# Five stacked units in the ring, projections a step earlier, weights loaded by stages, and half of the band masks added by VectorE

## The chip, the cores and the metric

The kernel runs on one core of a Trainium2 chip. The metric is device time in microseconds (us) of one execution. A profiled execution gives a trace of every instruction on the core's engines: PE (TensorE; PEld are its weight loads), DVE (VectorE), ACT (ScalarE), POOL (GpSimd) and SP (SyncE, which issues most DMAs).

## The reference

A model of four layers works on `x` of 8 batches, 256 tokens and 128 features. Each layer is an attention to `ctx_1024` and then a feed-forward part, both added to `x` through a gate, with a layer norm ahead. Layers 0 and 3 are banded attentions with 16 heads of 8 features:

```python
scores = jnp.einsum('bhqd,bhkd->bhqk', q, k) / np.sqrt(D_HEAD)
local = jnp.abs(idx[:, None] - idx[None, :]) <= WINDOW // 2
scores = jnp.where(local[None, None, :, :], scores, -jnp.inf)
attn = jax.nn.softmax(scores, axis=-1)
ctx = jnp.einsum('bhqk,bhkd->bhqd', attn, v)
```

Layer 1 has a wide attention with 16 heads of 64 features, layer 2 an attention with rotated keys and queries and 16 heads of 8. The feed-forward parts are three mixtures of 8 experts (layers 0, 2 and 3) and one with ternary weights (layer 1).

## The kernel before, in words

One program runs nine stages after each other: a start block, which loads `x` and weights and makes the first layer norm; the banded attention of layer 0; experts; the wide attention; the ternary part; the roped attention of layer 2; its experts; the banded attention of layer 3; its experts. Every stage is a block: all engines meet at its end. Inside a block each engine runs its own list, written out by loops, and the engines meet at semaphores.

**The ring.** The two banded attentions and the roped one share a scheme. The work is cut into 16 units, each half of the heads (8) of one batch. A unit's queries and keys, split into a high and a low part so that the products keep their precision, are laid out in `L_q_stack` and `L_k_stack`, a ring of `RING` = 4 slots, each 8 heads long. SP fills the slot of unit u by `stack(u)`: six DMAs of 64 KB from `L_parts` (line 262; 743 in the roped stage), and, from the second use of a slot on, a seventh that clears two rows from `zrow` (265). In step t of the loop PE makes the scores of unit t head by head (in the banded stages a product of a bf16 band mask with an identity, line 312, and on top of it in the same bank two products, line 322; 799 in the roped stage), DVE takes the row maximum of every head (565; 1084), PE turns the maxima of unit t-1, DVE makes two rows of shifts `L_sh` of them (571, 573), SP puts these into the stack (`shift(t-1)`, 272; 753), and PE makes the transposed scores of unit t-2, which subtract the maxima that way (333; 809). ACT takes exponents of these (444; 949), in the banded stages POOL cuts the band out of them (507, 513), and PE multiplies with the values (346; 822).

In step t SP issues `load_ctx`, then `stack(t+1)`, then `shift(t-1)`:

```python
                    if t >= 1 and t + 1 < U:
                        stack(t + 1)
                    if t >= 1 and t - 1 < U:
                        shift(t - 1)
```

`stack(u)` waits for the parts of the unit's batch and for the last transposed scores that read the slot before (unit u - RING). Queries and keys of batch b are projected in the even step 2b-2 at head 5 (`project_qk`, 296, 297); ACT writes the high parts (434, 437; 938, 942 in the roped stage) as soon as both stacks of the batch before have landed, since there is one buffer `L_parts`, and DVE the low parts (541, 543; 1056, 1058). The scores of unit t wait for its stack at head 0, the transposed ones of unit t-2 for its shift rows.

**Weights.** The start block's SP list (132) loads nearly all weights: those of the first attention, of the first experts, and of the wide, the ternary, the roped and the last stages, except the two large sets of layers 2 and 3, which are loaded as two DMAs of 2 MB each, in the roped stage's first step (765) and in the wide stage.

Of the kernel before, what the change touches and what calls it, by code (L numbers as in the profile page):

```python
# [14 lines left out]
F32 = mybir.dt.float32  # L15
# [16 lines left out]
E = 8  # L32
# [4 lines left out]
RING = 4  # L37
# [8 lines left out]
class Chip:  # L46


    def __init__(self, nc, ctx, arrays):
# [8 lines left out]
        self.zrow = sb("zrow", [2, S])  # L58
# [8 lines left out]
        self.clear_row = sb("clear_row", [P, D])  # L67
# [40 lines left out]
def start_block(c, weights, mask):  # L108
# [8 lines left out]
    with ExitStack() as own:  # L117
# [6 lines left out]
        with nc.Block() as block:  # L124
# [10 lines left out]
            def _(g):  # L135
                g.memset(c.clear_row[:], 0.0)
# [60 lines left out]
def banded_attention(c, L, w, gate):  # L197
# [10 lines left out]
    stack_loads = lambda u: 16 * (7 * (u // 2 + 1) - min(u // 2 + 1, RING // 2))  # L208
    pre = f"L{L}_"
    sem = lambda n: c.sublayer_sem(pre + n)  # L210
    (ct_in0, ct_in1, proj_q, proj_v, split_q, va_ready, stacked0, stacked1, n_ready, max_ready, shT_ready, sh_ready,
# [4 lines left out]
            "ctx_loaded0", "ctx_loaded1", "qk_projected", "v_projected", "qk_split", "v_ready", "stacked0",  # L216
            "stacked1", "scores_ready", "max_ready", "maxT_ready", "shift_ready", "shift_stacked",
# [4 lines left out]
    ct_in, stacked = [ct_in0, ct_in1], [stacked0, stacked1]  # L222
    with ExitStack() as own:
        sb = lambda n, s, d=F32: own.enter_context(nc.sbuf_tensor(pre + n, s, d))
        ct = sb("ct", [P, 2, S])
        parts = sb("parts", [P, 4, S], F32R)
# [13 lines left out]
        xn = sb("xn", [P, TPB, D])  # L240
        batch = lambda b: slice(TPB * b, TPB * (b + 1))

        with nc.Block() as block:
            @block.sync
            def _(sp):
# [5 lines left out]
                def stack(u):  # L251
# [7 lines left out]
                    for term, (qp, kp) in enumerate(((0, 2), (1, 2), (0, 3))):  # L259
                        for dst, part in ((QS, qp), (KS, kp)):  # L260
                            src = parts[hf * 64:hf * 64 + 64, part, :].bitcast(F32)
                            sp.dma_start(dst[DH * term:DH * (term + 1), r, :, :].bitcast(F32),
                                         src).then_inc(stacked[u % 2], 16)
                    if u >= RING:
                        sp.dma_start(QS[SHIFT_ROW:SHIFT_ROW + 2, r, :, :].bitcast(F32),
                                     c.zrow[:].unsqueeze(1).broadcast_to([2, HU, S])).then_inc(stacked[u % 2], 16)
# [12 lines left out]
                for t in range(U + 2):  # L279
                    if t % 2 == 0 and t // 2 + 2 < B:  # L280
                        load_ctx(t // 2 + 2)
                    if t >= 1 and t + 1 < U:
                        stack(t + 1)
                    if t >= 1 and t - 1 < U:
                        shift(t - 1)

            @block.tensor
            def _(pe):
                def project_qk(b):
                    xs = c.xnT[:, TPB * b:TPB * (b + 1), :].rearrange("p t n -> p (t n)")  # L290
                    need(pe, split_q, 4 * b)
                    need(pe, sh_ready, 4 * (b - 1))
# [22 lines left out]
                def scores(u, h):  # L315
                    n, r = u * HU + h, u % RING
                    need(pe, max_ready, n - 1)
                    if h == 0:
                        pe.wait_ge(stacked[u % 2], stack_loads(u))
                    put_mask(NPS[n % 2])  # L320
                    for t in range(TPB):
                        m = pe.matmul(NPS[n % 2][:, t * W:(t + 1) * W], QS[:, r, h, t * P:(t + 1) * P],  # L322
                                      KS[:, r, h, lo[t]:lo[t] + W], start=False, stop=True,
# [27 lines left out]
                def turn_max(u):  # L351
                    pe.wait_ge(max_ready, (u + 1) * HU)
                    need(pe, sh_ready, 2 * u)
                    if u % 2 == 0:
                        pe.wait_ge(split_q, 4 * min(B, u // 2 + 2))
                    else:
# [36 lines left out]
                project_v(0)  # L393
                for t in range(U + 6):
# [3 lines left out]
                    for h in range(HU):  # L398
# [29 lines left out]
            def _(act):  # L428
                def split_q_high(b):
                    act.wait_ge(proj_q, b + 1)  # L430
                    if b >= 1:
                        act.wait_ge(stacked[0], stack_loads(2 * b - 2))
                        act.wait_ge(stacked[1], stack_loads(2 * b - 1))
                    act.activation(parts[:, 0, :], PAB[:, 0:S], ACT.Identity, bias=w["bq"]).then_inc(split_q, 1)

                def split_k_high(b):
                    act.activation(parts[:, 2, :], PAB[:, S:2 * S], ACT.Identity, bias=w["bk"]).then_inc(split_q, 1)
# [26 lines left out]
                split_q_high(0)  # L464
                split_k_high(0)
                for t in range(U + 6):
# [3 lines left out]
                    for h in range(HU):  # L470
# [11 lines left out]
                        if h == 5 and even and t // 2 + 1 < B:  # L482
                            split_q_high(t // 2 + 1)
                        if h == 6 and even and t // 2 + 1 < B:
                            split_k_high(t // 2 + 1)

            @block.gpsimd
            def _(g):
                c.clear_spent(g)

                g.memset(QS[:, 0].bitcast(F32), 0.0).then_inc(q_cleared, 1)
                g.memset(va[:], 1.0).then_inc(zeroed, 1)
                for r in range(1, RING):
                    g.memset(QS[:, r].bitcast(F32), 0.0).then_inc(q_cleared, 1)
# [39 lines left out]
            def _(v):  # L534
                v3 = lambda ap: ap.rearrange("p (t h d) -> p t h d", t=TPB, h=H)

                def split_low(b):
# [3 lines left out]
                    v.scalar_tensor_tensor(parts[:, 1, :], PAB[:, 0:S], w["bq"], parts[:, 0, :].bitcast(F32),  # L541
                                           ALU.add, ALU.subtract).then_inc(split_q, 1)
                    v.scalar_tensor_tensor(parts[:, 3, :], PAB[:, S:2 * S], w["bk"],
                                           parts[:, 2, :].bitcast(F32), ALU.add, ALU.subtract).then_inc(split_q, 1)
# [15 lines left out]
                def maxima(u, h):  # L560
                    n = u * HU + h
                    v.wait_ge(n_ready, n + 1)
                    if h == 0:
                        need(v, shT_ready, u - 1)
                    v.tensor_reduce(mx[:, u % 2, h, :], NPS[n % 2][:, 0:TPB * W].rearrange("p (t n) -> p t n", t=TPB),  # L565
                                    AX.X, ALU.max).then_inc(max_ready, 1)
# [51 lines left out]
                split_low(0)  # L618
                place_v(0)
                for r in range(1, RING):  # L620
                    v.memset(KS[:, r].bitcast(F32), 1.0).then_inc(k_cleared, 1)
                for t in range(U + 6):
# [3 lines left out]
                    for h in range(HU):  # L626
                        if N:
                            maxima(t, h)
                        if h == 1:
# [10 lines left out]
                        if h == 6 and even and t // 2 + 1 < B:  # L640
# [2353 lines left out]
```

## Time and profile before

| | |
|---|---|
| median of three runs (lowest, highest) | 1614.24 us (1607.96, 1618.3) |
| the profiled execution, its span | 1609.27 us, 1607.5 us |
| mean granted TensorE clock | 0.895 of full |
| busy share of the span | PE 81%, PEld 66%, DVE 64%, ACT 49%, POOL 37% |

The time of a stage is read from where its block begins and ends on all engines. A row of a timeline has the start in us, the duration in us, the engine, the line and the operation with its tiles; in brackets stands how long the engine had been idle and what ended that.

### The profile page before, as it was taken

The numbers are of one execution on the slowest core, as the hardware profiler recorded it, in microseconds if no ns is written. First come the engines' busy times: TensorE is split into PE (matmuls) and PEld (weight loads), VectorE is DVE, ScalarE is ACT, GpSimd is POOL, SyncE is SP. The second block draws the span as 40 slices with busy tenths as digits, with TensorE's granted clock in tenths as the row PEclk, the third lists the DMA queues.
The fourth block names the chain that finished last, engine by engine and source line by source line (L and its number), as shares of the span: only waits on it lengthen the run. The fifth ranks groups of instructions, "written<-read, shape, count | busy, mean of one in ns | idle before, by whom it ended". The sixth has DMA issues, their size and how long they took to land. (4 is left out here: it accounts for less than half of the span.)

```text
span 1607.5 us, 28520 instructions
## 1 busy us (share of the span) xinstructions
PE 1297.7 (81%) x9212; PEld 1058.4 (66%) x9212; DVE 1032.0 (64%) x2837; ACT 795.2 (49%) x1946; POOL 591.6 (37%) x973
## 2 busy tenths in 40 slices
PE   1788978899499999999564788864916899779998
PEld 1677755799378888887343566643914777658887
DVE  3666745346487777778586678853335676478776
ACT  1244544110487777777351444542301454457886
POOL 5355650000254444444334010126055666632222
PEclk9998979799699999999786889986956999789999
DMA  6432300000730000000005323201113333022120
GB/s 209 54 47 44 41 2 1 1 1 1 244 98 5 4 5 4 1 2 1 0 1 136 47 46 46 41 11 42 35 35 50 51 51 44 2 54 61 52 60 14
DMA packets 63101, 66.14 MB, mean 41 GB/s; under 512 B 8219, under 2 KB 55260, under 8 KB 62316
## 3 DMA queue, kind: packets, MB, share of 16 engines
q1 hardware_dynamic: 61196, 60.71, 17.9%
q0 software_dynamic: 1760, 3.61, 1.0%
q8 instruction: 77, 1.26, 0.3%
q14 instruction: 68, 0.56, 0.1%
HBM read 31.42 MB, written 12.58 MB: 27 GB/s over the span
## 5 line engine op out<-in xcount | busy, mean ns | idle before, releaser
L2700 POOL TENSOR_SCALAR L_pn<-L_pn,L_rs 128x256 f32<-128x256 f32 x128 | 138.6, 1083 | 191.8 <-DVE L_rs L2722 189.1
L565 DVE TENSOR_REDUCE L_mx<-bank 128x2 f32<-128x384 f32 x256 | 138.9, 552 | 84.4 <-PE bank L322 83.1
L444 ACT ACTIVATE L_pt<-bank 128x384 f32<-128x384 f32 x256 | 124.7, 492 | 131.2 <-PE bank L333 123.4
L507 POOL TENSOR_SCALAR_AFFINE_SELECT L_pt<-L_pt 128x254 f32<-128x254 f32 x256 | 105.1, 411 | 133.7 <-ACT L_pt L444 132.2
L322 PE MATMUL bank<-L_k_stack,L_q_stack 128*128 128x192 f32 x512 | 138.4, 357 | 0.0
L2656 ACT ACTIVATE L_pn<-bank,L_nm 128x256 f32<-128x256 f32 x256 | 119.4, 474 | 23.3 <-DVE L_nm L2745 23.3
L312 PE MATMUL bank<-window_mask,identb 128*128 128x384 bf16 x256 | 92.0, 359 | 48.1 <-DMA L_k_stack<-L_parts 22.4
L2124 DVE TENSOR_TENSOR F_hl<-F_hs,F_hh 128x512 fp32r<-128x512 f32 x128 | 102.1, 823 | 36.1 <-ACT F_hh L2061 35.8
L333 PE MATMUL bank<-L_q_stack,L_k_stack 128*128 128x192 f32 x512 | 106.1, 294 | 6.0 <-DMA L_q_stack<-L_sh 5.6
L1084 DVE TENSOR_REDUCE L_mx<-bank 128x2 f32<-128x512 f32 x128 | 85.5, 681 | 35.2 <-PE bank L799 34.6
L513 POOL TENSOR_SCALAR_AFFINE_SELECT L_pt<-L_pt 128x254 f32<-128x254 f32 x256 | 105.0, 411 | 0.0
L322 PEld LDWEIGHTS bank<-L_k_stack,L_q_stack 128*128 128x128 f32 x512 | 102.6, 213 | 3.5 <-issue 0.3
L2745 DVE TENSOR_REDUCE L_nm<-bank 128x2 f32<-128x512 f32 x128 | 87.6, 684 | 19.9 <-PE bank L2532 18.7
L949 ACT ACTIVATE L_pt<-bank 128x512 f32<-128x512 f32 x128 | 73.9, 598 | 51.2 <-PE bank L809 50.2
L2098 POOL TENSOR_TENSOR F_sums<-F_sums 128x512 f32<-128x512 f32 x28 | 39.2, 1399 | 142.5 <-DVE F_sums L2138 142.5
L333 PEld LDWEIGHTS bank<-L_q_stack,L_k_stack 128*128 128x128 f32 x512 | 82.9, 205 | 11.7 <-issue 6.9
L2058 ACT ACTIVATE F_hs<-bank 128x512 f32<-128x512 f32 x128 | 75.9, 593 | 28.8 <-PE bank L2000 22.2
L2530 PE MATMUL bank<-L_kh,L_qh 128*128 128x256 f32 x256 | 83.5, 326 | 6.3 <-DVE L_kl L2717 6.3
L1334 PEld LDWEIGHTS bank<-place_early,F_ht 128*128 128x128 f32 x768 | 87.9, 194 | 0.6
L1334 PE MATMUL bank<-place_early,F_ht 128*128 128x128 f32 x768 | 88.0, 276 | 0.0
L2061 ACT CAST F_hh<-F_hs 128x512 fp32r<-128x512 f32 x128 | 79.5, 621 | 12.7 <-PE bank L2013 1.9
L799 PE MATMUL bank<-L_k_stack,L_q_stack 128*128 128x256 f32 x256 | 66.1, 346 | 21.8 <-DMA L_k_stack<-L_parts 14.7
(453 smaller groups left out, 3657.9 us busy)
## 6 DMA issues: line engine op xcount, KB each, us to landing
L_q_stack<-L_parts SPq DMA_DIRECT2D x144, 64.0 KB
L_k_stack<-L_parts SPq DMA_DIRECT2D x144, 64.0 KB
expert_rows<-clear_row SPq DMA_DIRECT2D x8, 1024.0 KB, 10.5
F_gb<-gate_rows SPq DMA_DIRECT2D x32, 256.0 KB, 4.1
L_ct<-in_ctxT SPq DMA_DIRECT2D x32, 128.0 KB, 3.3
place_early<-in_F_W SPq DMA_DIRECT2D x2, 2048.0 KB, 10.7
place_middle<-in_F_W SPq DMA_DIRECT2D x2, 2048.0 KB, 14.1
place_early<-in_F_W SPq DMA_DIRECT2D x1, 1536.0 KB
```

Of the source, the lines that this page charges most:

```text
L312: pe.matmul(bank[:, 0:TPB * W], c.identb[:], w["mask"][:].rearrange("p t n -> p (t n)"), start=True, stop=False, skip_group_check=True)
L322: m = pe.matmul(NPS[n % 2][:, t * W:(t + 1) * W], QS[:, r, h, t * P:(t + 1) * P], KS[:, r, h, lo[t]:lo[t] + W], start=False, stop=True, sk ...
L333: m = pe.matmul(TPS[n % 2][:, t * W:(t + 1) * W], KS[:, r, h, t * P:(t + 1) * P], QS[:, r, h, lo[t]:lo[t] + W], start=True, stop=True)
L444: act.activation(pt[:, n % PR, :, :], src, ACT.Exp, scale=scale).then_inc(p_ready, 1)
L507: g.affine_select(out=far, in_=far, compare_op=ALU.is_ge, fill=0.0, base=-1, pattern=[[WINDOW, TPB], [-1, P - 1]], channel_multiplier=1).t ...
L513: g.affine_select(out=near, in_=near, compare_op=ALU.is_ge, fill=0.0, base=WINDOW, pattern=[[-WINDOW, TPB], [1, P - 1]], channel_multiplie ...
L565: v.tensor_reduce(mx[:, u % 2, h, :], NPS[n % 2][:, 0:TPB * W].rearrange("p (t n) -> p t n", t=TPB), AX.X, ALU.max).then_inc(max_ready, 1)
L1334: m = pe.matmul(YB[n % 2][:, t * D:(t + 1) * D], ht[:, k % HR, f, t * P:(t + 1) * P], w["W2"][:, (x * FT + f) * D:(x * FT + f + 1) * D], s ...
L2124: v.tensor_tensor(hl[:, n % HRING, :], hs[:, f, :], hh[:, n % HRING, :].bitcast(F32), ALU.subtract).then_inc(hl_ready, 1)
L2656: act.activation(pn[:, n % 4, t, :], NPS[n % 2][:, t * S:(t + 1) * S], ACT.Exp, bias=nm[:, n % 4, t:t + 1], accum_out=sm[:, n % 4, t:t + 1 ...
L2700: g.tensor_scalar(pn[:, n % 4, 0, :], pn[:, n % 4, 0, :], rs[:, n % 4, 0:1], None, ALU.mult).then_inc(norm0_ready, 1)
L2745: v.tensor_reduce(nm[:, n % 4, :], NPS[n % 2][:, :].rearrange("p (t n) -> p t n", t=TPB), AX.X, ALU.max, negate=True).then_inc(max_ready, 1)
```

## The change

- The ring has five slots, each with a semaphore of its own; `L_parts` has two buffers, one for even and one for odd batches.
- `project_qk` of batch 1 comes ahead of the loop, those of later batches in the odd step 2b-3 with their splits, a step earlier than before. ACT waits for the stacks of two batches before.
- SP issues `stack(t+2)` ahead of `shift(t-1)` in step t, and after it two loads of weights from a list of the stage.
- The start block loads only the eight small weights of the first attention. The first experts' weights come in chunks in the steps of the first banded stage (nine of 256 KB and seven small ones), those of the wide and ternary stages at the start of the first experts' stage, the small ones of layers 2 and 3 in the wide stage, and the large ones in 16 chunks of 256 KB in the steps of the roped stage and of the last banded one.
- In the banded stages the heads with odd number lose the mask product on PE. DVE adds the mask and takes the maximum there by two `tensor_tensor_reduce`, each of 192 columns and followed by an instruction that reads the accumulator, in place of one `tensor_reduce` of 384 columns.
- DVE and POOL clear the slots in another order; `clear_row` is gone, and some small tiles are taken from other places.

```diff
-RING = 4
+RING = 5
-        parts = sb("parts", [P, 4, S], F32R)
+        parts = sb("parts", [P, 2, 4, S], F32R)
+        masked_by_max = lambda h: h % 2 == 1
...
-                    if t >= 1 and t + 1 < U:
-                        stack(t + 1)
+                    if t + 2 < U:
+                        stack(t + 2)
                     if t >= 1 and t - 1 < U:
                         shift(t - 1)
+                    for s, dst, src in next_loads[2 * t:2 * t + 2]:
+                        sp.dma_start(dst, src).then_inc(s, 16)
...
-                    put_mask(NPS[n % 2])
+                    masked = not masked_by_max(h)
+                    if masked:
+                        put_mask(NPS[n % 2])
...
-                            if even and t // 2 + 1 < B:
-                                project_qk(t // 2 + 1)
+                            if not even and (t + 3) // 2 < B:
+                                project_qk((t + 3) // 2)
...
-                    if b >= 1:
-                        act.wait_ge(stacked[0], stack_loads(2 * b - 2))
-                        act.wait_ge(stacked[1], stack_loads(2 * b - 1))
+                    if b >= 2:
+                        for u in (2 * b - 4, 2 * b - 3):
+                            act.wait_ge(stacked[u % RING], stack_loads(u))
...
+                    if masked_by_max(h):
+                        need(v, max_ready, n - 1)
+                        for t in range(TPB):
+                            i = v.tensor_tensor_reduce(banded_scores[:, t, :], NPS[n % 2][:, t * W:(t + 1) * W],
+                                                       w["mask"][:, t, :], 1.0, NEG, ALU.add, ALU.max,
+                                                       mx[:, u % 2, h, t:t + 1])
...
-        experts0 = Weights("experts0")
+        experts0 = Weights("experts0", in_band0)
+        experts0.load("W1", None, a["F0_W1"], first[:, 0:n], 3)
+        experts0.load("W2", None, a["F0_W2"], first[:, n:n + E * FT0 * D], 6)
...
-        att1 = Weights("att1")
+        att1 = Weights("att1", in_experts0)
...
+        experts2.load("W1", None, a["F2_W1"], middle[:, 0:E * F], 8)
+        experts2.load("W2", None, a["F2_W2"], middle[:, E * F:2 * E * F], 8)
...
+        experts3.load("W1", None, a["F3_W1"], last[:, 0:E * F], 8)
+        experts3.load("W2", None, a["F3_W2"], last[:, E * F:2 * E * F], 8)
```

SP in the first banded stage before: the last of the six loads of unit 2's stack, the shift rows of unit 0 (`L_sh`), the context of batch 3, and the stack of unit 3 with the shift of unit 1:

```order
L262 DMA L_k_stack<-L_parts 8x8x256
L272 DMA L_q_stack<-L_sh 1x8x256 x2
L249 DMA L_ct<-in_ctxT 128x256
L262 DMA L_q_stack<-L_parts 8x8x256
L262 DMA L_k_stack<-L_parts 8x8x256
L262 DMA L_q_stack<-L_parts 8x8x256
L262 DMA L_k_stack<-L_parts 8x8x256
L262 DMA L_q_stack<-L_parts 8x8x256
L262 DMA L_k_stack<-L_parts 8x8x256
L272 DMA L_q_stack<-L_sh 1x8x256 x2
```

The same place on SP now: the last load of unit 2's stack, two chunks of weights, the whole stack of unit 3, and only then the shift rows of unit 0:

```order
L261 DMA L_k_stack<-L_parts 8x8x256
L286 DMA place_first<-in_F_W 128x512 x2
L261 DMA L_q_stack<-L_parts 8x8x256
L261 DMA L_k_stack<-L_parts 8x8x256
L261 DMA L_q_stack<-L_parts 8x8x256
L261 DMA L_k_stack<-L_parts 8x8x256
L261 DMA L_q_stack<-L_parts 8x8x256
L261 DMA L_k_stack<-L_parts 8x8x256
L271 DMA L_q_stack<-L_sh 1x8x256 x2
L286 DMA place_first<-in_F_W 128x512 x2
```

Every stack has moved up by one unit against the shifts, and weights stand between them. DVE in the same stage before, from the maxima of unit 0 (`L_mx`, heads 0 to 6) over the splits of batch 1 and three more maxima (unit 0's last head, unit 1's first two) to the shift rows of unit 0:

```order
L565 TENSOR_REDUCE L_mx<-bank 128x2 x7
L541 SCALAR_TENSOR_TENSOR L_parts<-bank,att_bq,L_parts 128x256
L543 SCALAR_TENSOR_TENSOR L_parts<-bank,att_bk,L_parts 128x256
L565 TENSOR_REDUCE L_mx<-bank 128x2 x3
L571 TENSOR_SCALAR L_sh<-bank 8x256
L573 SCALAR_TENSOR_TENSOR L_sh<-bank,L_sh 8x256
```

DVE now, the same three maxima (unit 0's last head, unit 1's first two) and the shift rows of unit 0; the rows named ISA are a masked maximum's pieces and their accumulator reads:

```order
L574 ISA L_banded_scores,L_mx<-bank,window_mask 128x192
L574 ISA L_mx 128x1
L574 ISA L_banded_scores,L_mx<-bank,window_mask 128x192
L574 ISA L_mx 128x1
L578 TENSOR_REDUCE L_mx<-bank 128x2
L574 ISA L_banded_scores,L_mx<-bank,window_mask 128x192
L574 ISA L_mx 128x1
L574 ISA L_banded_scores,L_mx<-bank,window_mask 128x192
L574 ISA L_mx 128x1
L585 TENSOR_SCALAR L_sh<-bank 8x256
L587 SCALAR_TENSOR_TENSOR L_sh<-bank,L_sh 8x256
```

Four instructions stand in the place of every second reduction, ahead of the shift rows for which SP waits, and the splits have left the place between (they stand ahead of the loop for batch 1).

## Rows read from the trace of the kernel before

**Rows 1.** Windows (columns named): the start; rings, first scores of unit 2 to 15.

```profile
core 0: us, PE busy (x) PEld busy (x) DVE busy (x) ACT busy (x) POOL busy (x), PEclk, DMA share, GB/s
0.00:28.20 28.20, 4.43 (x16) 2.86 (x16) 9.21 (x48) 3.83 (x6) 8.27 (x23) 1.00 0.82 274
61.60:194.97 133.37, 118.72 (x1085) 100.62 (x1085) 89.36 (x261) 67.18 (x151) 82.12 (x216) 0.91 0.32 46
891.35:1040.18 148.83, 127.99 (x1058) 96.67 (x1059) 116.20 (x352) 75.17 (x152) 13.10 (x18) 0.95 0.30 45
1236.09:1366.14 130.05, 116.92 (x1084) 99.50 (x1084) 88.93 (x261) 66.17 (x151) 81.75 (x216) 0.93 0.33 47
```

**Rows 2.** Timeline of SP, start block and first banded stage.

```profile
6.93 0.43 SPq L132 DMA_DIRECT2D att_bo<-in_L_bo  x1
...
27.38 0.43 SPq L132 DMA_DIRECT2D att_bo<-in_L_bo  x1
28.22 0.80 SPq L249 DMA_DIRECT2D L_ct<-in_ctxT  x2
35.32 0.79 SPq L262 DMA_DIRECT2D L_q_stack<-L_parts  x1
```

**Rows 3.** Timeline of ACT, the end of its work in the start block.

```profile
15.67 0.58 ACT L160 COPY xnT<-bank 128x512 f32<-128x512 f32 x1 [0.74 <-PE bank L193]
```

**Rows 4.** Groups by line on PE, first banded ring, 61.60 to 194.97; last: idle before.

```profile
L333 PE MATMUL bank<-L_q_stack,L_k_stack 128*128 128x192 f32 x208 | 44.1, 296 | 2.7 <-DMA L_q_stack<-L_sh 2.5
L312 PE MATMUL bank<-window_mask,identb 128*128 128x384 bf16 x105 | 37.4, 356 | 15.2 <-DMA L_q_stack<-zrow 10.3 <-DMA L_k_stack<-L_parts 3.3 <-DVE L_mx L565 1.2
```

**Rows 5.** The same view and stretch, DVE.

```profile
L565 DVE TENSOR_REDUCE L_mx<-bank 128x2 f32<-128x384 f32 x104 | 56.4, 551 | 37.5 <-PE bank L322 37.0
```

**Rows 6.** Timeline of PE in the first banded ring.

```profile
61.60 0.48 PE L312 MATMUL bank<-window_mask,identb 128*128 128x384 bf16 x1 [3.33 <-DMA L_k_stack<-L_parts]
...
120.09 0.33 PE L312 MATMUL bank<-window_mask,identb 128*128 128x384 bf16 x1
...
120.46 0.38 PE L333 MATMUL bank<-L_q_stack,L_k_stack 128*128 128x192 f32 x2
120.72 0.34 PE L312 MATMUL bank<-window_mask,identb 128*128 128x384 bf16 x1
...
124.08 0.32 PE L312 MATMUL bank<-window_mask,identb 128*128 128x384 bf16 x1 [1.81 <-DMA L_q_stack<-zrow]
...
125.20 0.44 PE L333 MATMUL bank<-L_q_stack,L_k_stack 128*128 128x192 f32 x2 [0.60 <-DMA L_q_stack<-L_sh]
```

**Rows 7.** Timeline of SP before that wait, and the next stack.

```profile
114.09 0.66 SPq L262 DMA_DIRECT2D L_q_stack<-L_parts  x1
...
118.89 1.37 SPq L272 DMA_DIRECT2D L_q_stack<-L_sh  x2
...
121.56 0.66 SPq L262 DMA_DIRECT2D L_q_stack<-L_parts  x1
```

**Rows 8.** Timeline of DVE: two reductions in a row, and a reduction with accumulator read.

```profile
52.59 1.01 DVE L565 TENSOR_REDUCE L_mx<-bank 128x2 f32<-128x384 f32 x2
...
238.03 0.35 DVE L1476 TENSOR_SCALAR_CACHE_REDUCE F_msk<-F_pT,F_cand 128x128 f32<-128x128 f32 x1
238.30 0.08 DVE L1476 DVE_READ_ACCUMULATOR F_msk<-F_pT,F_cand 128x1 f32 x1
```

**Rows 9.** Chunk prices: DMA issues of the page, KB each, us to landing.

```profile
place_middle<-in_F_W SPq DMA_DIRECT2D x2, 2048.0 KB, 14.1
```

**Rows 10.** Waits in the roped ring, 891.35 to 1040.18: total us, times, longest.

```profile
DVE L_mx L1084 <- PE bank L799: 28.4, 21, 5.4
...
ACT L_parts L938 <- DMA L_q_stack<-zrow: 12.6, 5, 2.9
```

**Rows 11.** Timeline in the roped stage: SP's first stack.

```profile
859.16 0.70 SPq L743 DMA_DIRECT2D L_q_stack<-L_parts  x1
```

**Rows 12.** Timeline of PE there: unit 2's first scores.

```profile
891.35 0.77 PE L799 MATMUL bank<-L_k_stack,L_q_stack 128*128 128x256 f32 x2 [5.33 <-DMA L_k_stack<-L_parts]
```

More of the change, by code:

```diff
@@ L221, in banded_attention @@
             "gated_bias", "biased"))
-    ct_in, stacked = [ct_in0, ct_in1], [stacked0, stacked1]
+    ct_in, stacked = [ct_in0, ct_in1], [sem(f"stacked{r}") for r in range(RING)]
     with ExitStack() as own:
@@ L463, in _ @@
                     act.wait_ge(s, all_loads)
-                split_q_high(0)
-                split_k_high(0)
+                for b in range(2):
+                    split_q_high(b)
+                    split_k_high(b)
                 for t in range(U + 6):
@@ L972, in _ @@
                     act.wait_ge(s, all_loads)
-                split_q_high(0)
-                split_k_high(0)
+                for b in range(2):
+                    split_q_high(b)
+                    split_k_high(b)
                 for t in range(U + 6):
@@ L1377, in _ @@
                     turn_ln(NC - 1)
-            if store:
-                @block.sync
-                def _(sp):
-                    out, stored = store
-                    for q in range(NC):
-                        part = slice(CH * q, CH * (q + 1))
-                        sp.wait_ge(added, CH * E * (q + 1))
-                        sp.dma_start(out[:, part, :], c.x[:, part, :]).then_inc(stored, 16)
-                    sp.wait_ge(stored, 16 * NC)
+            @block.sync
+            def _(sp):
+                for s, dst, src in next_loads:
+                    sp.dma_start(dst, src).then_inc(s, 16)
             @block.scalar
@@ L2804, in program, with __init__, load @@
         stored = c.sem("stored")
-        at_start, after_experts0, after_ternary = [], [], []
+        at_start, in_band0, in_experts0, in_wide, in_roped, in_band3 = [], [], [], [], [], []
         FT0, FT = -(-F0 // P), F // P
-        mid = ctx.enter_context(ExitStack())
-        early = ctx.enter_context(nc.sbuf_tensor("place_early", [P, 2 * E * F], F32, side="right"))
-        middle = mid.enter_context(nc.sbuf_tensor("place_middle", [P, 2 * E * F], F32, side="right"))
+        n = E // GROUP0 * FT0 * P
+        first_place, middle_place = ExitStack(), ExitStack()
+        middle = middle_place.enter_context(nc.sbuf_tensor("place_middle", [P, 2 * E * F], F32, side="right"))
+        first = first_place.enter_context(nc.sbuf_tensor("place_first", [P, n + E * FT0 * D], F32, side="right"))
         class Weights(dict):
-            def __init__(self, name):
+            def __init__(self, name, when):
                 super().__init__()
-                self.name, self.sem, self.count = name, c.sem(name + "_loaded"), 0
-            def load(self, key, shape, src, place=None, when=at_start):
+                self.name, self.sem, self.count, self.when = name, c.sem(name + "_loaded"), 0, when
+            def load(self, key, shape, src, place=None, chunks=1):
                 self[key] = c.sb(f"{self.name}_{key}", shape, F32)[:] if place is None else place
-                self.count += 16
-                when.append((self.sem, self[key], src))
+                if chunks == 1:
+                    self.when.append((self.sem, self[key], src))
+                else:
+                    size = src.shape[1] // chunks
+                    for k in range(chunks):
+                        part = slice(k * size, (k + 1) * size)
+                        self.when.append((self.sem, self[key][:, part], src[:, part]))
+                self.count += 16 * chunks
                 self["loaded"] = [(self.sem, self.count)]
@@ L2861, in program @@
         att1.load("gate", [P, 1], wide("L1_gate"))
-        ternary = Weights("ternary")
+        ternary = Weights("ternary", in_experts0)
         for k, key in enumerate(("WfT", "WpT")):
@@ L2911, in program @@
             c.end_sublayer()
-        banded_attention(c, 3, att3, gate_att(3))
+        middle_place.close()
+        last = ctx.enter_context(nc.sbuf_tensor("place_last", [P, 2 * E * F], F32, side="right"))
+        experts3 = Weights("experts3", in_band3)
+        experts3.load("W1", None, a["F3_W1"], last[:, 0:E * F], 8)
+        experts3.load("W2", None, a["F3_W2"], last[:, E * F:2 * E * F], 8)
+        experts3["loaded"] = experts3["loaded"] + route3["loaded"]
+        experts3.update(Wr=route3["Wr"], before=route3["before"])
+        banded_attention(c, 3, att3, gate_att(3), in_band3)
         c.end_sublayer()
-        mid.close()
         four_ffn(c, experts3, gate_ffn(3), (out, stored))
```

223 lines of the change are left out of this document (115 added, 108 removed).

## The prediction

> **What bounds the kernel now.** I read the windows by stage first. In the start block every engine is mostly idle while SP issues loads [rows 1]: its last one is issued at 27.38 us [rows 2], though ACT, the last engine with work there, is done at 15.67 + 0.58 = 16.25 us [rows 3]. In the three rings I look at the stretch from unit 2's first scores to unit 15's, 13 steps: 133.37 / 13 = 10.26 us a step in the first banded stage, 10.00 in the last, 11.45 in the roped one [rows 1]. No engine fills a step: in the first banded ring PE is busy for 118.72 / 13 = 9.13 us of it and DVE for 6.87 us; in the roped ring PE for 9.85 and DVE for 8.94 us [rows 1].
>
> What holds PE is read from the idle time before its groups: 10.3 and 3.3 us until a stack has landed and 2.5 us until shift rows have [rows 4], 16.1 us or 1.24 us a step. One such place shows how: the stack's first load is issued at 114.09 us, the scores that need it start at 124.08 (10.0 us later), the shift rows behind it are issued at 118.89, and the transposed scores that need those start at 125.20 [rows 6, 7]. DVE's own idle time, 37.0 us until scores are there [rows 5], is 2.85 us a step and partly the same wait. In the roped ring ACT stands for 12.6 us because the one parts buffer is still being read by a stack [rows 10], 2.5 us each second step, and DVE's 28.4 us behind PE [rows 10] follow. PE's granted clock is 0.91, 0.95 and 0.93 in the three rings [rows 1]; at the full one a head's four products and its mask take 120.72 - 120.09 = 0.63 us, of it 0.37 up to the transposed scores [rows 6].
>
> **The start.** The eight loads left end at 6.93 + 0.43 us [rows 2], so ACT's 16.25 us becomes the end. From the last load's end, 27.81, to the next block's first DMA lie 0.41 us [rows 2]. The next block begins at 16.25 + 0.41 = 16.7 instead of 28.2 us: **-11.6 us**. The loads that are gone from here are issued by SP elsewhere; those of the wide and ternary stages run in the experts' stage beside which no DMA of a ring stands, and cost nothing as long as that stage (over 150 us) covers them. The others lie in the rings and are costed there.
>
> **The masks.** PE loses four mask products a unit. Two scores with a mask begin 0.37 us ahead of the next product, two transposed ones without 0.26 [rows 6], so a mask is worth about 0.11 us, 0.4 us a unit, and PE has that to spare while DVE and the transfers set the step. DVE gains instructions. The nearest row is the reduction of 128 columns with an accumulator read: 0.35 us, the read beginning 0.27 us after it and lasting 0.08, so 0.35 us from one to the next [rows 8]. The plain reduction of 384 columns takes 0.551 us [rows 5]; between the two, 192 columns come to 0.35 + 64 x 0.20 / 256 = 0.40 us, and 0.40 from start to start with the read. A head then has 0.80 us in place of 0.551 (of which two in a row take 1.01 us [rows 8], 0.46 each from start to start). Bounds: 0.70 a head if 192 columns cost no more than 128, and 1.6 if adding and reducing were done one after the other (2 x 0.8). I take 0.80 to 0.96 (full durations), the nearest in form: +0.35 to 0.41 a head, +1.4 to 1.6 us a unit. DVE's step goes from 6.87 to about 8.4 us, still under the 10.26 of now. This also delays the shift rows, by one masked head, 0.35 us.
>
> The row of two reductions shows the second starting before the first's 0.55 us are over. The Trainium skill, VectorE: DVE Perf Modes, section "The DRAIN you can't avoid", says that the next operation cannot start until the pipe is empty, and its rules for authors advise fewer operations. This case's row (1.01 us for two of 0.551) stands against the first; by it a head would take the full durations, 0.96, and a step 0.6 us more than by the pitch of 0.80. It speaks against the masks' move, and is within the range taken.
>
> **The rings.** Scores no longer wait for a stack just issued: it is issued a step earlier. What stays is the chain through the shift rows: `stack(t+2)` is issued when the transposed scores of unit t-3 are done, `shift(t-1)` lies behind it, and transposed scores of unit t-1 wait for that, two steps after those of t-3 began. From the stack's first issue to the shift rows' use 125.20 - 114.09 = 11.1 us pass [rows 6, 7]; the seven eighths of a step of DVE ahead of that are 7.3 us. Two steps cannot be shorter than 18.4 us, one not than 9.2. DVE's 8.4 with 0.9 us of the waits that do not hang on stacks (half of 2.85 - 1.24) gives 9.3. **I take 9.3 us for a banded step.**
>
> Weights add to the queue in loading steps. Two transfers of 2 MB land in 14.1 us [rows 9]; 16 chunks of 256 KB then cost 0.9 us each, if the two ran together, 1.8 if each had its own 14.1. Two chunks a step push the next stack by 1.8 to 3.5 us if the queue is never empty, and by nothing if they pass while SP waits. The first spread over a two-step chain is 0.9 a step; I take 0.5, the middle between that and nothing: 9.8 us for a loading step. Behind unit 2's scores lie three such steps in the first banded stage (nine chunks, of which two pairs come before) and six in the last.
>
> The ring's filling gets longer. Before, from the first stack's issue at 35.32 to unit 2's scores at 61.60 26.3 us pass [rows 2, 6]. Now the transposed scores of unit 0, first thing in step 2, wait for shift rows that are queued behind four stacks and two chunks. A stack takes some 7 us (two are issued 121.56 - 114.09 = 7.47 us apart with a shift between, [rows 7]): 4 x 7 + 1.8 + 1.4 for the shift's issue (1.37, [rows 7]) = 31.2 us, **+4.9 us** in each banded stage (from +2 with 6.3 a stack to +8). In the roped one 891.35 - 859.16 = 32.2 us pass before [rows 11, 12], since the 4 MB lie ahead of unit 2's stack; there -1.0.
>
> The roped ring: ACT's 12.6 us go with the second parts buffer, and the wait for stacks at head 0. DVE's 8.94 is next, with the same 0.9 and loading steps (six of 13 at +0.5 to 1): 10.3 us a step. I take 13 x (11.45 - 10.3) = 15.0.
>
> **The sum**, against the profiled execution's 1609.27: start -11.6; first banded ring -13 x 0.96 = -12.5, + 4.9 filling, + 3 x 0.5 loading = -6.1; last banded ring -13 x 0.70 = -9.1, + 4.9, + 6 x 0.5 = -1.2; roped -15.0 - 1.0 = -16.0. Together -34.9: 1574.4. The median of the runs, 1614.24, lies 5.0 above that execution, and so I put the median of the new kernel at **1579 us**.
>
> **The rivals.**
>
> *Only the start is won.* The shift rows take the place of the stack as the wait: if with a fuller queue the 11.1 us become 13, two steps are 20.4, and a step 10.2. Nothing gained in the rings, the filling lost: -11.6 + 2 x 4.9 = -1.8, 1612 for the median. For it: at 125.20 PE waited for shift rows 0.60 us again [rows 6], right after the stack's wait. Against: the wait for shift rows is 2.5 of 16.1 us [rows 4].
>
> *DVE becomes the bound.* At 1.2 us a masked head (half-way to the upper bound) its step is 6.87 + 4 x 0.65 = 9.5, with 0.9 of waits 10.4: +1.8 and +5.2 in the two banded rings, filling + 9.8, start -11.6, roped -16: -10.8, 1603. For it: no row of this operation exists. Against: the row nearest in form.
>
> *Slower: weights and stacks share the queue.* At 1.76 us a chunk (14.1 us for one transfer of 2 MB, by eighths, [rows 9]) a loading step is the stack's 10.0 + 3.5 = 13.5 us: three of 3.2 in the first banded ring, six of 3.5 in the last, six of 2.05 in the roped one, 43 us; the filling 2 x (4.9 + 1.7) and the roped one's + 0.7, start -11.6: +45, 1659. It decides from about 1.3 us a chunk on, where the loading steps eat what the start gives.
>
> The Trainium skill, DMA: Bandwidth & Descriptors, section "Queues, rings and completion order", says that each DMA engine consumes a ring's descriptors in order, which is the mechanism of this rival and of the first; no row here shows one engine's order, only that shift rows issued at 118.89 were used at 125.20.
>
> *Better:* the clock rises with the waits gone (0.91 to 1) and the banded step is 8.6, DVE's own: 2 x 13 x 0.7 = 18 less, 1561.
>
> **How the numbers follow.** The forecast gets 0.50, better 0.10, only the start 0.15, DVE 0.15, slower 0.10. A change under 1% (16 us) is about what a measurement of this kernel cannot tell from none. Faster by over that: 0.50 + 0.10 and a part of DVE's (below 1598), 0.05, and of the start's, 0.03: 0.68; slower by over it 0.10; the rest, 0.22, within. The range goes down to 1557, the better case with a little more from the start, and up to 1612, where only the start is won; what lies outside is the slower rival and the ends, under 2 in 10.
>
> **What would show it.** The next stage's first DMA at 16.7 us; scores of unit 2 to 15 in 122 us in the first banded stage, 124 in the last, 134 in the roped one; no wait of scores for a stack or of ACT for the parts; DVE's masked head at 0.8 to 0.96 us and DVE the busiest engine; PE waiting for shift rows in loading steps. It is wrong if the time from unit 2 to 15 stays at 130 us or more, or if a masked head takes 1.2 us.

## The result, and the profile after

The changed kernel takes 1623.93 us (median of eight runs, 1617.14 to 1631.03) against 1613.14 us of the kernel before in eight runs: a ratio of 1.0074, interval 1.0052 to 1.0095. It is slower by 0.7%, where 2.2% faster was forecast, and lies outside the range. Its profiled execution has a span of 1615.4 us, 7.9 more than before, at a mean clock of 0.88.

By stages, from the ends of the stages in the two traces: the start -11.7 us, the first banded stage +9.8, the experts after it -1.0, the roped stage -3.4, the last banded stage +13.2, the others together +1.0. The start gave what was forecast. SP in the kernel after (timeline), the last load of the start block and the first DMA of the next:

```profile
6.93 0.43 SPq L131 DMA_DIRECT2D att_bo<-in_L_bo  x1
16.49 0.81 SPq L248 DMA_DIRECT2D L_ct<-in_ctxT  x2
```

28.22 became 16.49 [rows 2]. The rings lost it. The windows from unit 2's first scores to unit 15's (first banded, roped, last banded), and below them two windows inside the first:

```profile
core 0: us, PE busy (x) PEld busy (x) DVE busy (x) ACT busy (x) POOL busy (x), PEclk, DMA share, GB/s
51.37:193.00 141.63, 115.43 (x1029) 96.58 (x1030) 93.59 (x421) 65.77 (x149) 81.83 (x216) 0.88 0.34 54
887.40:1034.60 147.20, 127.04 (x1052) 96.09 (x1053) 116.62 (x350) 76.86 (x152) 13.11 (x18) 0.93 0.39 67
1232.75:1373.90 141.15, 117.87 (x1029) 97.98 (x1030) 93.00 (x421) 65.51 (x150) 81.81 (x216) 0.86 0.40 67
104.20:114.30 10.10, 9.74 (x67) 8.71 (x67) 6.40 (x30) 3.93 (x9) 5.32 (x14) 0.76 0.27 45
114.30:122.10 7.80, 7.34 (x81) 6.05 (x79) 7.35 (x33) 5.46 (x14) 6.12 (x17) 1.00 0.28 42
```

133.4 us became 141.6 and 130.1 became 141.2 [rows 1], 10.9 us a step in place of the forecast 9.3. PE's granted clock fell from 0.91 to 0.88 and from 0.93 to 0.86. In the groups by line on PE in the first ring, scores wait for nothing any more; transposed scores do, and for one thing (the last column is the idle time before):

```profile
L325 PE MATMUL bank<-L_k_stack,L_q_stack 128*128 128x192 f32 x208 | 51.4, 332 | 0.3 <-DVE L_mx L574 0.2
L336 PE MATMUL bank<-L_q_stack,L_k_stack 128*128 128x192 f32 x208 | 45.9, 306 | 21.9 <-DMA L_q_stack<-L_sh 21.9
```

Before, that stretch had 10.3 + 3.3 us for stacks and 2.5 for shift rows [rows 4]. The 16.1 us did not go; they became 21.9 us for shift rows alone. They come in bursts, each second step. SP in the kernel after (timeline), a stack, the shift rows of unit 5 behind it, the next stack, and the shift rows of unit 6:

```profile
92.81 0.66 SPq L261 DMA_DIRECT2D L_q_stack<-L_parts  x1
...
96.81 0.69 SPq L264 DMA_DIRECT2D L_q_stack<-zrow  x1
97.61 1.38 SPq L271 DMA_DIRECT2D L_q_stack<-L_sh  x2
...
100.02 0.66 SPq L261 DMA_DIRECT2D L_q_stack<-L_parts  x1
...
107.12 1.38 SPq L271 DMA_DIRECT2D L_q_stack<-L_sh  x2
```

And PE there (timeline): step 7 begins, waits for the shift rows of unit 5, runs; steps 8 and 9 begin, and the next wait ends:

```profile
99.39 0.50 PE L325 MATMUL bank<-L_k_stack,L_q_stack 128*128 128x192 f32 x2
104.21 0.71 PE L336 MATMUL bank<-L_q_stack,L_k_stack 128*128 128x192 f32 x2 [4.33 <-DMA L_q_stack<-L_sh]
...
114.14 0.39 PE L336 MATMUL bank<-L_q_stack,L_k_stack 128*128 128x192 f32 x2
...
115.62 0.39 PE L336 MATMUL bank<-L_q_stack,L_k_stack 128*128 128x192 f32 x2
...
121.96 0.39 PE L336 MATMUL bank<-L_q_stack,L_k_stack 128*128 128x192 f32 x2
...
127.52 0.71 PE L336 MATMUL bank<-L_q_stack,L_k_stack 128*128 128x192 f32 x2 [3.92 <-DMA L_q_stack<-L_sh]
```

The stack is issued from 92.81 to 97.50, only then the shift rows at 97.61, and they are used 11.4 us after the stack's first issue. PE has stood for 4.33 us by then. After that its eight pairs of transposed scores begin between 104.21 and 114.14, 9.9 us, at a mean clock of 0.76 (part of it at the lower of the two levels, 1.2 and 2.4 GHz); in the step without a wait, which has less work between them, they begin between 115.62 and 121.96, 6.3 us, at the full one. What the clock alone costs is measured below (e7). From one wait's end to the next are 127.52 - 104.21 = 23.3 us for two steps; the kernel before has 125.20 - 102.84 = 22.4 at the same place and less later.

### The profile page after: what moved, and what is told of

Same layout as the page of the kernel before. It is cut to its first block and busy times, and to the rows that moved or that the text cites. A ratio compares the mean times of both kernels' runs of the same rounds, so it can differ in the third digit from the quotient of the medians.

```text
span 1615.4 us, 28848 instructions
## 1 busy us (share of the span) xinstructions
PE 1305.2 (81%) x9084; PEld 1060.0 (66%) x9084; DVE 1045.8 (65%) x3224; ACT 794.9 (49%) x1946; POOL 596.9 (37%) x975
## 5 line engine op out<-in xcount | busy, mean ns | idle before, releaser
L336 PE MATMUL bank<-L_q_stack,L_k_stack 128*128 128x192 f32 x512 | 110.9, 305 | 41.5 <-DMA L_q_stack<-L_sh 41.3
L325 PE MATMUL bank<-L_k_stack,L_q_stack 128*128 128x192 f32 x512 | 131.8, 350 | 5.3 <-DVE L_mx L574 5.0
L2675 ACT ACTIVATE L_pn<-bank,L_nm 128x256 f32<-128x256 f32 x256 | 119.4, 474 | 23.3 <-DVE L_nm L2764 23.3
L336 PEld LDWEIGHTS bank<-L_q_stack,L_k_stack 128*128 128x128 f32 x512 | 87.4, 216 | 47.6 <-issue 39.4
L574 DVE CUSTOM_DVE_ANT_0 L_banded_scores<-bank,window_mask 128x192 bf16<-128x192 f32 x256 | 79.9, 349 | 51.7 <-PE bank L325 51.3
L578 DVE TENSOR_REDUCE L_mx<-bank 128x2 f32<-128x384 f32 x128 | 70.6, 552 | 52.8 <-PE bank L325 51.6
L1358 PEld LDWEIGHTS bank<-place_first,F_ht 128*128 128x128 f32 x768 | 87.8, 193 | 0.6
L1358 PE MATMUL bank<-place_first,F_ht 128*128 128x128 f32 x768 | 88.0, 276 | 0.0
```

Source lines behind the costliest of these rows:

```text
L336: m = pe.matmul(TPS[n % 2][:, t * W:(t + 1) * W], KS[:, r, h, t * P:(t + 1) * P], QS[:, r, h, lo[t]:lo[t] + W], start=True, stop=True)
L1358: m = pe.matmul(YB[n % 2][:, t * D:(t + 1) * D], ht[:, k % HR, f, t * P:(t + 1) * P], w["W2"][:, (x * FT + f) * D:(x * FT + f + 1) * D], s ...
L2675: act.activation(pn[:, n % 4, t, :], NPS[n % 2][:, t * S:(t + 1) * S], ACT.Exp, bias=nm[:, n % 4, t:t + 1], accum_out=sm[:, n % 4, t:t + 1 ...
```

## The experiments

Three theories were set against each other. A: the shift rows wait behind a stack, and each burst of waiting also lowers the clock of the step behind it. B: the masked maxima make VectorE's part longer. C: the weights hold up the stacks.

**e1, shift rows first.** The changed kernel, in all three rings:

```diff
-                    if t + 2 < U:
-                        stack(t + 2)
                     if t >= 1 and t - 1 < U:
                         shift(t - 1)
+                    if t + 2 < U:
+                        stack(t + 2)
```

> The changed kernel with one exchange: in every step SP issues the shift rows of unit t-1 ahead of the stack of unit t+2, in the three rings. Theory A (the shift rows wait behind a stack, and each such wait of about 4 us also halves the clock of the step behind it, 10.0 us against 6.5): the waits for shift rows in the banded rings, 41.3 us in 15 places, go nearly all, with them the slow steps; unit 2 to 15 falls from 141.6 and 141.2 us to about 115, and the whole to about 1570. Theory B (the masked maxima on VectorE make the step longer): no change, above 1610. Theory C (weights in the queue hold the stacks): the wait moves to the stacks, total within 10 us of the changed kernel's 1624.

1550.51 us (1547.11 to 1554.15), ratio to the kernel before 0.962, interval 0.9588 to 0.9653. The windows of the rings in e1:

```profile
52.03:160.15 108.12, 102.04 (x1029) 84.22 (x1030) 91.63 (x421) 65.63 (x149) 81.41 (x216) 1.00 0.49 75
853.67:999.95 146.28, 126.60 (x1053) 96.31 (x1053) 116.32 (x350) 76.52 (x152) 13.12 (x18) 0.93 0.43 71
1198.85:1310.18 111.33, 103.66 (x1030) 85.77 (x1030) 91.35 (x421) 65.41 (x150) 81.28 (x216) 0.98 0.54 88
```

8.3 and 8.6 us a step, PE 94 and 93% busy, the clock 1.00 and 0.98. The waits in e1's first ring (us in all, times, longest) hold 1.9 us for shift rows in place of 21.9:

```profile
DVE L_mx L578 <- PE bank L325: 9.7, 13, 0.8
...
PE bank L336 <- DMA L_q_stack<-L_sh: 1.9, 2, 1.4
```

The same step in e1 (timeline of SP): shift rows of unit 5 and 6, each ahead of a stack (that of unit 8, issued from 90.45 on, is needed at 102.77, 12.3 us later); the transposed scores of unit 5 begin at 94.10 without a wait.

```profile
88.97 1.38 SPq L271 DMA_DIRECT2D L_q_stack<-L_sh  x2
90.45 0.66 SPq L261 DMA_DIRECT2D L_q_stack<-L_parts  x1
...
96.21 1.39 SPq L271 DMA_DIRECT2D L_q_stack<-L_sh  x2
```

Theory A holds for the banded rings: an order of two statements is worth 30 to 33 us in each, more than the expected fall to about 115 us (1570 in all). The roped ring hardly moves (147.2 to 146.3): no such wait was there.

**e2, masks on TensorE.** The changed kernel with

```diff
-        masked_by_max = lambda h: h % 2 == 1
+        masked_by_max = lambda h: False
```

> The changed kernel with all band masks back on TensorE. Theory A: the chain from the stack's issue to the shift rows stays, so the waits of about 4 us stay; within 8 us of the changed kernel. Theory B: unit 2 to 15 falls by 10 us or more in each banded ring. Theory C: no change.

1622.96 us (1621.4 to 1626.93), the same as the changed kernel. The waits of e2's first ring:

```profile
PE bank L336 <- DMA L_q_stack<-L_sh: 20.2, 7, 3.9
```

Unit 2 to 15 takes 144.6 and 143.3 us, not less but 2 to 3 us more. B falls.

**e3, weights after the ring.** The changed kernel with the banded stages' weights issued in the last step:

```diff
-                    for s, dst, src in next_loads[2 * t:2 * t + 2]:
-                        sp.dma_start(dst, src).then_inc(s, 16)
+                    if t == U - 1:
+                        for s, dst, src in next_loads:
+                            sp.dma_start(dst, src).then_inc(s, 16)
```

> The changed kernel, the weights of the banded stages issued all together in the last ring step and no longer two a step. Theory A: the waits for shift rows stay, since they also stand in steps without weights (units 9 and 11 of the first banded ring): unit 2 to 15 stays above 135 us in both rings. Theory C: it falls to 122 or less. The total may rise as the experts' stage then waits for its weights.

1631.98 us (1626.39 to 1633.31). Unit 2 to 15 takes 144.8 and 141.8 us, with 23.2 us of waits for shift rows in the first ring. C falls: the chunks cost the rings nothing that shows. The rest of the stage behind unit 15's first scores grew by 3.2 and 5.8 us: the shift rows of the last unit now lay behind the weights, and PE waited 2.2 and 5.1 us for them.

**e4, the kernel before with masked maxima.** Only that part of the change in the kernel before.

```diff
+        masked_by_max = lambda h: h % 2 == 1
...
-                    put_mask(NPS[n % 2])
+                    masked = not masked_by_max(h)
+                    if masked:
+                        put_mask(NPS[n % 2])
...
+                        for t in range(TPB):
+                            i = v.tensor_tensor_reduce(banded_scores[:, t, :], NPS[n % 2][:, t * W:(t + 1) * W],
```

> The kernel before with only the masked maxima of odd heads moved to VectorE. Theory A: 0 to -10 us in all, since PE loses 0.1 us a head and VectorE's new maxima take 0.55 us from start to start against 0.47. Theory B: slower by 10 us or more.

1607.54 us (1601.55 to 1615.16), ratio 0.9989, interval 0.9968 to 1.0011: no difference.

**e5, the order alone.** The kernel before with the same two statements exchanged, ring of four, projections late.

```diff
-                    if t >= 1 and t + 1 < U:
-                        stack(t + 1)
                     if t >= 1 and t - 1 < U:
                         shift(t - 1)
+                    if t >= 1 and t + 1 < U:
+                        stack(t + 1)
```

> The kernel before (ring of four, projections late, all else unchanged) with SP issuing the shift rows ahead of the next stack. If the order alone is what was worth 61 us in e1, this is faster than the kernel before by 30 us or more. If the fifth slot and the early projection are needed for it, scores wait longer for their stack, which now is issued only after the shift rows of the step (some 3 us later, and 10 us to land): 2 to 3 us a step in 40 steps, 1650 to 1730.

1816.41 us (1815.46 to 1817.16), ratio 1.1271: far slower, and by well more than was expected. The first ring takes 196.8 us. Its waits:

```profile
PE bank L312 <- DMA L_q_stack<-zrow: 44.7, 12, 4.6
DVE L_parts L541 <- ACT L_parts L437: 37.6, 6, 7.1
ACT L_parts L434 <- DMA L_q_stack<-zrow: 31.6, 5, 7.3
```

Scores wait for a stack that is issued late, and with one parts buffer ScalarE then waits for that stack too, before the next batch can be split; I had priced only the first. The change's five slots, two buffers and early projections are what makes the other order possible; e5 does not part them, e9 does so for the fifth slot.

**e6, e1 with masks on TensorE**, by the edit of e2.

> e1 with all band masks on TensorE. Theory: with the waits gone TensorE, busy 102.0 of 108.1 us there, is the bound of the banded rings, and four masks a unit of 0.11 to 0.16 us come back onto it: +0.4 to 0.6 us a step, rings +6 to +8 us each, 1563 to 1567 in all. Rival (VectorE, 91.6 of 108.1 us, is the bound): no change or a gain of up to 5 us.

1554.91 us (1550.97 to 1559.75), ratio 0.9654, interval 0.9617 to 0.9692, which overlaps e1's. The rings take 111.2 and 111.9 us, 3.1 and 0.5 more than in e1, PE 97% busy in the first. In the profiled rings the direction is that of the theory, at a quarter of its size; the medians do not tell it from the rival's "no change".

**e7, a filled wait.** The changed kernel with useless work for PE where it waits:

```diff
                         if N:
                             scores(t, h)
+                        if N and h == 0 and t % 2 == 1 and 3 <= t <= 13:
+                            need(pe, max_ready, t * HU)
+                            for _ in range(24):
+                                put_mask(NPS[1])
```

> The changed kernel with extra work on TensorE: in the odd steps 3 to 13 of the banded rings, between the first scores and the transposed scores that wait, 24 more mask products (about 0.16 us each) into a bank that the next scores overwrite. Theory (the clock that falls behind the wait is half of the loss): the step behind it takes 7 us in place of 10, the chain from there to the next shift rows is 3 us shorter, unit 2 to 15 falls from 141 to 120 to 128 us in both rings, 1590 to 1600 in all. Rival (the wait alone counts): the extra work changes nothing or adds some us, 1624 or more.

1601.98 us (1598.67 to 1604.88), faster than the changed kernel by 22 us, 15.6 in the profiled executions, though PE does more. PE in step 7 (timeline), and the windows of the step behind the wait and of the ring:

```profile
102.25 4.07 PE L313 MATMUL bank<-window_mask,identb 128*128 128x384 bf16 x24
106.71 0.44 PE L336 MATMUL bank<-L_q_stack,L_k_stack 128*128 128x192 f32 x2 [0.39 <-DMA L_q_stack<-L_sh]
```

```profile
106.70:114.50 7.80, 7.63 (x67) 6.58 (x67) 6.15 (x30) 3.90 (x9) 5.28 (x14) 1.00 0.36 58
51.56:184.79 133.23, 128.32 (x1173) 101.31 (x1174) 92.29 (x421) 65.63 (x149) 81.56 (x216) 1.00 0.37 58
```

The clock stays at 1.00 (0.99 in the last banded ring), the step behind the wait takes 7.8 us where it took 10.1, and the rings 133.2 and 133.4 us: 8 us less each. So of the 30 to 33 us between the changed kernel and e1 in a ring at least a quarter is the clock. It is the least, since the 4.07 us of products also stand where the changed kernel waits for less: in step 3 its transposed scores (first row, the changed kernel) begin 4 us earlier than those of e7 (second row):

```profile
61.63 0.44 PE L336 MATMUL bank<-L_q_stack,L_k_stack 128*128 128x192 f32 x2 [1.26 <-DMA L_q_stack<-L_sh]
```

```profile
65.58 0.50 PE L336 MATMUL bank<-L_q_stack,L_k_stack 128*128 128x192 f32 x2
```

I had expected 120 to 128: the loop through the stack stays. In e7 (timelines of PE and SP) the last pair of that step, the next stack, and the next use of shift rows:

```profile
114.32 0.39 PE L336 MATMUL bank<-L_q_stack,L_k_stack 128*128 128x192 f32 x2
...
116.71 0.66 SPq L261 DMA_DIRECT2D L_q_stack<-L_parts  x1
...
127.52 0.44 PE L336 MATMUL bank<-L_q_stack,L_k_stack 128*128 128x192 f32 x2
```

Two steps take 127.52 - 106.71 = 20.8 us in place of 23.3, where two of e1's 8.3 are 16.6: in this part of the ring the clock is 2.5 of 6.7 us, the rest the wait.

**e8, roped projections at head 6.** e1 with

```diff
-                        if h == 5 and t % 2 == 1 and (t + 3) // 2 < B:
+                        if h == 6 and t % 2 == 1 and (t + 3) // 2 < B:
                             project_qk((t + 3) // 2)
```

and the splits of ScalarE and VectorE one head later.

> e1 with the projection of the roped stage at head 6 in place of 5 (TensorE, and the splits of ScalarE and VectorE one head later with it), so that it no longer stands right behind the products with the values. Theory (in the roped ring VectorE waits 2.2 us each second step because TensorE makes values and projection in a row between two scores): a part of that goes, the roped ring falls from 146.3 by 4 to 9 us. Rival (VectorE's own work, 8.9 us a step, and the chain behind the splits set the time): within 2 us of 146.3 or above.

1550.71 us (1548.38 to 1551.82), ratio 0.9622: as e1. The roped ring takes 140.6 us, 5.7 less, but the tail behind unit 15 2.7 more (46.3 against 43.5); what is left of the gain, 3.0 us in the profiled stage, is not to be told apart in the medians. Nor is the 5.7 clear of the spread between profiles: with e1's roped code the ring takes 146.3, 144.1 and 143.7 us (e1, e6, e9), with e8's 140.6 and 143.0 (e8, e10). VectorE's waits for the scores, 23.8 us in e1's ring, still are 20.9 in e8's, up to 2.3 each. So the theory is not shown.

**e9, four slots in e1's banded stages**, a ring of four with shift rows first and projections early.

```diff
     U = 2 * B
+    RING = 4
```

> e1 with four slots in place of five in the two banded rings alone (projections a step early, shift rows first, roped stage unchanged). Theory (the fifth slot is what lets the stack be issued a whole step before its use): a stack then waits for the last transposed scores of the step, and lands 10 us later, about when its scores are due or up to 4 us after: rings +10 to +40 us each, 1575 to 1630 in all. Rival (shift rows first and the early projection are enough): rings within 4 us of 108.1 and 111.3, total within 8 of 1550.

1603.88 us (1588.4 to 1608.4), ratio 0.9935, interval 0.9903 to 0.9967. The rings take 139.1 and 141.0 us. Waits in the first one, for the stack and for the shift rows again:

```profile
PE bank L337 <- DMA L_q_stack<-L_sh: 12.6, 7, 4.3
...
PE bank L314 <- DMA L_q_stack<-zrow: 7.5, 6, 1.7
```

The fifth slot is worth about 30 us a banded ring, once shift rows go first; without it the stack is issued at a step's end (93.56 to 98.26 for one, the next shift rows at 99.86) and stands in the next shift rows' way.

**e10, masks of six heads on VectorE**, all but heads 0 and 4, in e8, each masked maximum waiting for the one before:

```diff
-        masked_by_max = lambda h: h % 2 == 1
+        masked_by_max = lambda h: h not in (0, 4)
...
-                        need(v, max_ready, n - 1)
+                        need(v, max_ready, n)
```

> e8 with VectorE adding the mask in six of eight heads (all but heads 0 and 4) in place of four; each masked maximum waits for the one before it, since they share one scratch. Theory (TensorE, busy 94% of the ring, is the bound): two masks of 0.11 to 0.16 us less a step, rings 3 to 4 us shorter each, 1543 to 1546 in all. Rival (VectorE is as close, 85% and a wait more a head): no change or up to 8 us slower.

1557.44 us (1557.02 to 1558.44), slower than e8 by 7. The rings take 111.9 and 113.9 us, 4 and 3 more. VectorE is busy for 95.7 us of the first. The rival holds: with waits out of the way two masks fewer on TensorE buy nothing, and half the heads is the best of the three splits run (e6, e1, e10). How much of the 7 us is the added wait was not tried.

## Why the prediction was wrong

**The step that failed** is the one on the rings that says: "the seven eighths of a step of DVE ahead of that are 7.3 us. Two steps cannot be shorter than 18.4 us, one not than 9.2." The chain was the right one (stack, shift rows behind it, transposed scores two steps later), and its queue part was right: 11.1 us forecast, 127.52 - 116.52 = 11.0 measured. The part ahead of it was not. From a wait's end to the next stack's first issue 116.52 - 104.21 = 12.3 us pass, not 7.3: 9.9 us until the last transposed scores begin, and 2.4 from there until the stack is issued. SP's wait ahead of that stack, and what VectorE and SP do there (timelines):

```profile
SPq L261 <- DVE L_parts L549: 1.9, 1, 1.9
```

```profile
116.03 0.47 DVE L549 SCALAR_TENSOR_TENSOR L_parts<-bank,att_bk,L_parts 128x256 fp32r<-128x256 f32 x1
...
116.52 0.66 SPq L261 DMA_DIRECT2D L_q_stack<-L_parts  x1
```

Two terms were put at nothing. One is the clock behind the wait, in a chain that contains a wait: at 1.00 the same transposed scores begin within 114.32 - 106.71 = 7.6 us (e7), near the forecast 7.3 and 2.3 less than 9.9. The other is the new batch's parts. The prediction has `stack(t+2)` issued "when the transposed scores of unit t-3 are done", but in this ring the stack of an even unit from 4 on waits longer, for VectorE's low parts of its batch, here until 116.03 + 0.47 = 116.50; these 2.4 us stand in e7 too (116.71 - 114.32). 7.6 + 2.3 + 2.4 = 12.3, and 12.3 + 11.0 is the 23.3 us that two steps take. What earlier parts would be worth was not tried.

The trace of the kernel before had the sum already: a wait of PE for shift rows ends at 102.84 (below), and the next stack is issued at 114.09 [rows 7], 11.25 us later and not 7.3.

```profile
102.84 0.72 PE L333 MATMUL bank<-L_q_stack,L_k_stack 128*128 128x192 f32 x2 [0.45 <-DMA L_q_stack<-L_sh]
```

The same chain bounded the kernel before, which I had not seen: there the stack of unit t+1 and now that of t+2 are issued at the same moment, when the transposed scores of step t-1 and, each second time, the new parts are done, and the shift rows lie behind it either way. That PE waited for the stack first (1.81 us) and for the shift rows then (0.60) [rows 6] made the stack look like the cause of 13.6 us. Take its wait away, and PE comes to the other one earlier and stands there for 4.33. "Against: the wait for shift rows is 2.5 of 16.1 us" counted a wait that stood in another's shadow.

**The rival "Only the start is won"** named this mechanism, with 1612 us; the median is 12 above it. It set a longer queue time as its condition (13 us); that stayed at 11, and the part ahead was the long one. It had a chance of 0.15. The prediction's own sign of being wrong, 130 us or more from unit 2 to 15, was met with 141.6 and 141.2.

**The start**: -11.6 forecast, -11.7 measured.

**The filling**: +4.9 forecast in each banded stage. From the stage's first DMA to unit 2's scores 51.37 - 16.49 = 34.9 us pass, 33.4 before: +1.5, and +2.4 in the last.

**The masks**: 0.80 us a masked head forecast, 0.55 measured. VectorE in the kernel after (timeline), one plain maximum and one masked:

```profile
116.42 0.54 DVE L578 TENSOR_REDUCE L_mx<-bank 128x2 f32<-128x384 f32 x1
116.88 0.34 DVE L574 CUSTOM_DVE_ANT_0 L_banded_scores<-bank,window_mask 128x192 bf16<-128x192 f32 x1
117.16 0.08 DVE L574 DVE_READ_ACCUMULATOR2_ANT L_mx<- 128x1 f32 x1
117.16 0.35 DVE L574 CUSTOM_DVE_ANT_0 L_banded_scores<-bank,window_mask 128x192 bf16<-128x192 f32 x1
117.43 0.08 DVE L574 DVE_READ_ACCUMULATOR2_ANT L_mx<- 128x1 f32 x1
117.43 0.41 DVE L585 TENSOR_SCALAR L_sh<-bank 8x256 fp32r<-8x256 f32 x1
```

From 116.88 to 117.43, two pieces with their reads take 0.55 us, 0.09 more than the plain one's 0.46; the reads cost nothing, since the next instruction starts with them. The term of 1.4 to 1.6 us a unit was four times too large, and DVE's busy time rose by 0.3 us a step (93.59 against 89.36 [rows 1]). By the rule that the prediction takes from the Trainium skill, VectorE: DVE Perf Modes, section "The DRAIN you can't avoid", a masked head would take the full durations, 0.34 + 0.08 + 0.35 + 0.08 = 0.85 us. The same section adds that a next operation that is not held starts earlier, which the prediction left out; the 0.55 us here agree with the addition. The move is worth 0 to 3 us a ring (e2, e4, e6).

**The weights**: 0.5 us a loading step forecast, nothing seen (e3). The slower rival's 1.76 us a chunk was out of reach.

**The roped ring**: -15.0 forecast, -1.6 measured. I counted ScalarE's 12.6 us of waiting as time of the ring. VectorE waited for ScalarE's parts for 4.0 us there in all (waits in the kernel before, 891.35 to 1040.18):

```profile
DVE L_parts L1058 <- ACT L_parts L942: 2.8, 6, 0.5
...
DVE L_kf L1053 <- ACT L_parts L938: 1.2, 3, 0.6
```

Its long idle time, 2.2 us in each second step, ends with scores from PE, which makes values and projections in a row between two scores. It is still there after (timeline of VectorE):

```profile
978.29 0.69 DVE L1105 TENSOR_REDUCE L_mx<-bank 128x2 f32<-128x512 f32 x1 [2.17 <-PE bank L815]
```

e8 parts the two, and its gain is not clear of the spread. What sets the roped ring's time stays open.

## What to carry to other kernels

When a change removes a wait, look for the next one in the same loop and add up the whole loop, with the clock that the trace shows behind the wait, not the full one, and on to the instruction that really releases the next transfer; a short wait right behind a long one may be the same loop's. In a queue shared by a long transfer that is needed late and a short one that is needed soon, the short one goes first, and the spare slot is what makes that order affordable: in the banded rings neither is worth anything here without the other (the changed kernel, e9), and with both and the start's 11.7 us the kernel is 3.8% faster than before (e1).

## What the runs showed of the hardware

A wait of 4.33 us cost PE a lower clock in the step behind it: 0.76 in the mean, and 10.1 us for what takes 7.8 at 1.00. 24 useless products that took 4.07 us in the place of the wait kept the clock at 1.00, and the kernel was 22 us faster for work that nobody needs (e7). On VectorE the instruction that reads an accumulator cost nothing where another followed: the next piece began at the same time, 117.16, as the read.
